# Attention stage: the output norm moved to ScalarE a tile at a time, and VectorE's jobs in another order

### What does this kernel compute?

```
xn = layernorm(x)
X = heads(lrelu(xn @ W_lin + b_lin)); q = heads(lrelu(xn @ W_q)); k = heads(lrelu(xn @ W_k))
adj_h = adj[:, None] * sigmoid(einsum('bhxd,bhyd->bhxy', q, k) * hd ** -0.5)
deg = sum(adj_h, -1); dis = where(deg > 0, deg ** -0.5, 0)
Y = einsum('bhxy,bhyd->bhxd', dis[..., :, None] * adj_h * dis[..., None, :], X)
x = x + (Y - mean(Y)) * rsqrt(var(Y) + 1e-5) * ln_g + ln_b
```

### What does the change do?

ScalarE applies mean and inverse deviation to Y, a tile of 128 rows at a time, in steps 10 to 14 (`Y_BY_ACT`), with an offset that GpSimd forms; VectorE multiplies by the gain and adds the rest in one pass each, the latter at the first step of the next graph, and the store and the reload of R follow it. VectorE's jobs of a step stand ahead of the step's product instead of behind it; the input norm is applied at step 7 instead of 4; the statistics are taken in two halves of four tiles; the leak of X is one pass. The transposes of Y go to M at steps 4 and 5. GpSimd issues the gathers in other portions.

```diff
+    def half_stats(self, dve, x, part):
+        for t in part:
+            dve.bn_stats(self.st[:, t, :], x[:, t, :])
...
+    def offset(self, pool, shift, i, u, ready):
+        pool.wait_ge(self.rstd_ready, i + 1)
+        pool.tensor_tensor(shift[:, :], self.mean[u][:, :], self.rstd[u][:, :], ALU.mult).then_inc(ready, 1)
...
-SIDE = {0: ("k1", 0), 1: ("q1", 0), 2: ("deg1", -1), 3: ("y0", -2), 5: ("y1", -2), 6: ("x0", 0), 7: ("x1", 0),
-        8: ("xn0", 1), 9: ("xn1", 1), 10: ("deg0", 0), 11: ("q0", 1), 13: ("k0", 1)}
+AHEAD = {1: 1, 2: 4}
+AFTER_DEGREES = {0: ("k1", 0), 1: ("q1", 0), 2: ("deg1", -1), 6: ("x0", 0), 7: ("x1", 0), 10: ("deg0", 0), 11: ("q0", 1), 13: ("k0", 1)}
+AFTER_PRODUCTS = {4: ("y0", -2), 5: ("y1", -2), 9: ("xn0", 1), 10: ("xn1", 1)}
+Y_BY_ACT = {10: range(1), 11: range(1, 2), 12: range(2, 5), 13: range(5, 6), 14: range(6, T)}
...
+def tail_of(i, n):
+    if (i, n) == (B, STEPS - 1):
+        return B - 2
+    return i - 3 if n == 0 and 0 <= i - 3 < B - 2 else None
...
+            def store_Y(i):
+                sp.wait_ge(out_ready, i + 1)
+                sp.dma_start(tiled(x_out[i]), Y[:, :, :]).then_inc(stored, 16)
...
-                    if n == 2 and is_graph(i - 2) and i - 2 < B - 1:
-                        wait(sp, out_ready, i - 2)
+                    if n == 2 and 0 <= i - 3 < B - 2:
+                        store_Y(i - 3)
+                    if n == 2 and 0 <= i - 2 < B - 1:
                         sp.dma_start(R[:, :, :], tiled(kept[i - 2])).then_inc(r_loaded, 16)
                     if n == 11 and is_graph(i + 2):
                         load_x(i + 2)
                     if n == 11 and i + 2 == B:
...
-                gather(i + 2, range(1 if i == 1 else 4))
+                ahead = AHEAD.get(i, 7)
+                gather(i + 2, range(ahead))
...
-                gather(i + 2, range(4, 16))
+                gather(i + 2, range(ahead, 12))
                 if is_graph(i - 2) and i - 2 < B - 1:
                     norm_y.power(pool, power, i - 2, i % 2)
+                    wait(pool, yn_ready, i - 2)
+                    norm_y.offset(pool, yshift, i - 2, i % 2, yshift_ready)
+                gather(i + 2, range(12, 16))
...
-                    behind = side_job(*divmod(g - 1, STEPS)) if g > 0 else None
-                    if behind and not in_quarters(behind[0]):
-                        side(*behind)
+                    job = after_products(i, n)
+                    if job:
+                        side(*job)
                     if is_graph(i):
                         scores(i, n)
                     if g >= 2 and is_graph((g - 2) // STEPS):
                         degrees(*divmod(g - 2, STEPS))
-                    job = side_job(i, n)
-                    if job and in_quarters(job[0]):
+                    job = after_degrees(i, n)
+                    if job:
                         side(*job)
...
+            def normalise_Y(i, part):
+                act.wait_ge(yshift_ready, i + 1)
+                for t in part:
+                    ins = act.activation(Y[:, t, :], Y[:, t, :], ACT.Identity, bias=yshift[:, t:t + 1],
+                                         scale=norm_y.rstd[i % 2][:, t:t + 1])
+                if T - 1 in part:
+                    ins.then_inc(yn_ready, 1)
...
+                    if 2 <= i <= B and n in Y_BY_ACT:
+                        normalise_Y(i - 2, Y_BY_ACT[n])
...
+            def measure_x(i):
+                wait_x(i)
+                norm_in.half_stats(dve, X, range(4))
...
+            def measure_y(i):
+                dve.wait_ge(side_free, full["y0", i])
+                norm_y.half_stats(dve, Y, range(4))
             def stats_y(i):
                 dve.wait_ge(side_free, full["y1", i])
-                norm_y.stats(dve, Y, i, i % 2)
-            def gain_Y(i, half):
-                for t in range(4 * half, 4 * half + 4):
-                    ins = dve.scalar_tensor_tensor(out=Y[:, t, :], in0=Y[:, t, :], scalar=norm_y.mean[i % 2][:, t:t + 1],
-                                                   in1=gain[:, :], op0=ALU.subtract, op1=ALU.mult)
-                ins.then_inc(yg_ready, 1)
+                norm_y.stats(dve, Y, i, i % 2, range(4, T), -1)
+            def gain_Y(i):
+                dve.wait_ge(yn_ready, i + 1)
+                dve.tensor_tensor(Y[:, :, :], Y[:, :, :], gain[:, :].unsqueeze(1).to_broadcast([P, T, D]), ALU.mult).then_inc(yg_ready, 1)
             def finish(i):
-                dve.wait_ge(yg_ready, NH * i + NH)
+                dve.wait_ge(yg_ready, i + 1)
                 dve.wait_ge(shifted, i + 1)
-                dve.wait_ge(norm_y.rstd_ready, i + 1)
-                for t in range(T):
-                    ins = dve.scalar_tensor_tensor(out=Y[:, t, :], in0=Y[:, t, :], scalar=norm_y.rstd[i % 2][:, t:t + 1],
-                                                   in1=R[:, t, :], op0=ALU.mult, op1=ALU.add)
-                ins.then_inc(out_ready, 1)
+                dve.tensor_tensor(Y[:, :, :], Y[:, :, :], R[:, :, :], ALU.add).then_inc(out_ready, 1)
...
+            def leak_X(i):
+                dve.wait_ge(side_free, full["x1", i])
+                chain.step(leak(flat(XR[:, :, :])))
...
             for i in range(B + 2):
+                y = i - 2 if 0 <= i - 2 < B - 1 else None
                 for n in range(STEPS):
+                    if n == 15 and is_graph(i):
+                        scale_X(i, 0)
+                    if n == 15 and y is not None:
+                        gain_Y(y)
+                    if tail_of(i, n) is not None:
+                        finish(tail_of(i, n))
+                    if n == 0 and i == 2:
+                        add_x(3)
+                    if n == 1 and is_graph(i):
+                        leak_qk(K, i, "k1")
                     if n == 2 and is_graph(i - 1):
                         read_degrees(i - 1, 1)
+                    if n == 2 and is_graph(i):
+                        leak_qk(Q, i, "q1")
+                    if n == 3 and 2 <= i < B:
+                        stats_x(i + 1)
+                    if n == 4 and y is not None:
+                        scale_Y(y, 0)
+                    if n == 4 and is_graph(i - 1):
+                        scale_X(i - 1, 1)
+                    if n == 5 and y is not None:
+                        scale_Y(y, 1)
+                        measure_y(y)
                     if n in (6, 7) and is_graph(i):
-                        make_X(i, n - 6)
+                        add_bias(i, n - 6)
+                    if n == 7 and 2 <= i < B - 1:
+                        apply_x(i + 1)
+                    if n == 7 and i + 1 == B:
+                        apply_next()
+                    if n == 8 and y is not None:
+                        stats_y(y)
+                    if n == 9 and y is not None:
+                        shift_R(y)
+                    if n == 8 and i + 1 == B:
+                        fold_weights()
                     if n == 10 and is_graph(i):
                         read_degrees(i, 0)
-                    if n == 1 and is_graph(i):
-                        leak_qk(K, i, "k1")
+                    if n == 11 and is_graph(i):
+                        leak_X(i)
+                    if n == 12 and is_graph(i + 1):
+                        leak_qk(Q, i + 1, "q0")
+                    if n == (15 if i == 1 else 12) and DVE_SUMS <= i + 2 < B:
+                        add_pair(i + 2)
+                    if n == 13 and i > 1 and i + 2 < B:
+                        add_x(i + 2)
+                    if n == 13 and i + 1 == B:
+                        read_fold()
+                    if n == 14 and is_graph(i + 1):
+                        leak_qk(K, i + 1, "k0")
+                    if n == 14 and DVE_SUMS < i + 2 <= B:
+                        measure_x(i + 2)
                     if is_graph(i):
                         multiply(STEPS * i + n)
-                    if n in (3, 5) and is_graph(i - 2) and i - 2 < B - 1:
-                        scale_Y(i - 2, n // 4)
-                    if n == 4 and is_graph(i - 1):
-                        scale_X(i - 1, 1)
-                    if n == stats_step(i) and i < B:
+                    if i < len(STATS_AT) and n == STATS_AT[i]:
                         stats_x(i + 1)
-                    if n == 2 and is_graph(i):
-                        leak_qk(Q, i, "q1")
-                    if n == (stats_step(i) + 2 if i < len(STATS_AT) else 4) and is_graph(i + 1):
+                    if i < len(STATS_AT) and n == STATS_AT[i] + 2:
                         apply_x(i + 1)
-                    if n == 4 and i + 1 == B:
-                        apply_next()
-                    if n == 7 and i + 1 == B:
-                        fold_weights()
-                    if n == 12 and i + 1 == B:
-                        read_fold()
-                    if n == 5 and is_graph(i - 2) and i - 2 < B - 1:
-                        shift_R(i - 2)
```

(78 more changed lines are left out.)

### What does the profiler show before the change?

One profiled execution on the slowest core, in us unless ns is written; L12 is line 12 of the kernel. 1 busy time (PEld: TensorE's weight loads), 2 busy tenths in 40 slices (PEclk: granted clock), 3 DMA queues, 4 the chain that ended last, 5 costly groups with the idle time before them and its releaser, 6 DMA issues. The chain is left out here.

```text
span 1525.4 us, 27015 instructions
## 1 busy us (share of the span) xinstructions
PE 1381.5 (91%) x9990; PEld 814.6 (53%) x9990; DVE 996.9 (65%) x2209; ACT 751.4 (49%) x1189; POOL 658.6 (43%) x487
## 2 busy tenths in 40 slices
PE   4999999669999999987888999989999788999998
PEld 2455555448999999763222222222323366773488
DVE  2467777442333333237888999999999599976732
ACT  3365655523444444424655556556555367874110
POOL 1117776740000000165868675865322389981000
PEclk9999999889999999999999999999999999999999
DMA  9747737235777777444333344343332231004024
GB/s 292 266 168 278 259 120 231 89 105 153 231 230 228 228 235 229 143 132 140 119 107 117 110 120 139 103 127 116 106 110 77 65 100 42 15 1 91 1 85 139
DMA packets 207607, 215.39 MB, mean 141 GB/s; under 512 B 23269, under 2 KB 164709, under 8 KB 207476
## 3 DMA queue, kind: packets, MB, share of 16 engines
q1 hardware_dynamic: 199284, 196.81, 42.2%
q0 software_dynamic: 8192, 16.86, 3.6%
HBM read 168.54 MB, written 45.07 MB: 140 GB/s over the span
## 5 line engine op out<-in xcount | busy, mean ns | idle before, releaser
L1421 ACT ACTIVATE c_AH<-c_S 128x2048 f32<-128x2048 f32 x128 | 240.7, 1880 | 193.7 <-PE c_S L1310 179.8
L1451 DVE TENSOR_TENSOR c_AH<-c_AH,c_A 128x2048 f32<-128x2048 f32 x128 | 292.3, 2287 | 26.6 <-ACT c_AH L1421 22.1
L1254 POOL DMA_INDIRECT G<-ys,slots x102 | 182.4, 1788 | 90.1 <-DVE x L1461 61.5
L817 ACT ACTIVATE a_A<-a_DG,a_A 128x256 f32<-128x256 f32 (+1 forms) x192 | 93.6, 527 | 239.6 <-PE a_DG L684 193.8
L537 POOL DMA_INDIRECT rows<-a_S,a_slots x128 | 133.6, 1044 | 56.3 <-issue 39.3
L564 POOL DMA_INDIRECT a_A<-ys,slots x16 | 16.2, 1016 | 308.7 <-DMA ys<-a_A 304.1
L1337 PE MATMUL c_DG<-c_AH,c_ones 128*32 128x512 f32 x1024 | 138.1, 612 | 8.3 <-DVE c_AH L1451 8.2
L1310 PE MATMUL c_S<-c_Q,c_K 32*128 32x512 f32 x928 | 132.3, 639 | 14.3 <-DVE c_K L1547 5.8
L1323 PE MATMUL c_YA<-c_AH,c_XT 128*32 128x512 f32 x1024 | 136.4, 594 | 8.4 <-DVE c_XT L1515 8.4
L655 PE MATMUL a_AG<-a_A,x 128*128 128x512 f32 x256 | 114.1, 599 | 5.1 <-DVE a_Z L898 3.8
L697 PE MATMUL a_AG<-a_A 128*128 128x128 f32 x848 | 105.2, 278 | 4.7 <-issue 4.6
(11 more groups left out here) (392 smaller groups left out, 2530.6 us busy)
## 6 DMA issues: line engine op xcount, KB each, us to landing
a_A<-in_dram SPq DMA_DIRECT2D x72, 578.0 KB, 3.9
a_A<-in_dram SPq DMA_DIRECT2D x32, 1024.0 KB
c_A<-in_dram SPq DMA_DIRECT2D x128, 256.0 KB
a_A<-rows SPq DMA_DIRECT2D x71, 129.0 KB, 3.2
ys<-a_A SPq DMA_DIRECT2D x71, 128.0 KB, 2.5
a_X<-in_dram SPq DMA_DIRECT2D x8, 512.0 KB
a_R<-in_dram SPq DMA_DIRECT2D x8, 512.0 KB
stream<-a_R SPq DMA_DIRECT2D x8, 512.0 KB
```

What stands on the lines that cost most here:

```text
L817: act.activation(hT[g % 2][:, f, 0:size(g)], up_bank(g, f)[:, 0:size(g)], ACT.Gelu, bias=w_of(g)[:, F_N + f:F_N + f + 1]).then_inc(h_ready, 1)
L1254: pool.indirect_dma_start(Gt[k][:, t, :], None, ys, bass.IndirectOffsetOnAxis(ap=slots[:, k, T * i + t:T * i + t + 1], axis=0), bounds_che ...
L1421: act.activation(AH[g % UNITS][:, :, :], S[:, :, :], ACT.Sigmoid, scale=HD ** -0.5).then_inc(att_ready, 1)
L1451: dve.tensor_tensor(ah[:, :, :], ah[:, :, :], A[g % ADJ_BUFS][:, :].unsqueeze(1).to_broadcast([P, HEADS, HALF]), ALU.mult).then_inc(ah_dve, 1)
```

### What were the times without the change?

| | us |
|---|---|
| median of 3 runs (lowest, highest) | 1530.57 (1526.31, 1532.04) |
| the profiled execution: its time, its span | 1527.13, 1525.4 |
| busy in the span: TensorE, VectorE, ScalarE, GpSimd | 1381.5, 996.9, 751.4, 658.6 |
| first and last product with the adjacency start at | 700.5, 1178.5 |

### What happened to the run time?

New time over old: 1.0045, so close to no change.

The changed kernel takes 1537.26 us (median of 42 runs, 1528.0 to 1548.35) against 1530.29 us before (42 runs, 1524.66 to 1542.6): a ratio of 1.0045, 95% interval 1.0029 to 1.0060. It is slower by about 7 us.

What follows compares the result with a forecast made beforehand. It took TensorE and VectorE as both nearly full, with TensorE's gaps ending on VectorE and its own order the next limit. 1530.6 - 17 + 3 = 1516.6; it predicted 1517 us, between 1501 and 1531.

Steps and rivals of the forecast that it cites:

- TensorE's three waits for VectorE: Attention stage, 760 to 1120 us: waits for scaled X 6.4, leaked K 5.8, Y 5.7 us; 17 of 17.9 us expected back.
- a net 14 us: Whole kernel: 17 us of TensorE's waits regained, less about 3 us for a longer stage end, from 1530.6 to 1516.6 us.
- VectorE gets 2 us lighter per graph: Output norm on VectorE: subtract-and-gain and closing instructions, 4.4 us a graph, become two passes of 1.22 us each.
- TensorE's own order becomes the limit: Attention stage: with VectorE 2 us lighter per graph and its three releases earlier, TensorE's order was to set the pace.
- What the moved jobs wait for is finished before that step's sigmoid, so the move itself adds no wait.: VectorE's jobs moved ahead of the step's product, where it would otherwise wait for the sigmoid: no added wait claimed.
- The strongest way to a slower kernel: Step 12: VectorE's pair sum waits 4 us for late gathers in five graphs; about 1540 us; chance of slower 0.12.
- The end of the stage gets 3 us longer.: Attention stage's end: statistics, power, offset, ScalarE passes, gain and closing sum follow one another, adding about 3 us, an estimate.

### Why was the prediction wrong?

The main cause of the loss is the place of four gathers in GpSimd's order. The change puts them behind the output norm's power and offset; VectorE's sum of the gathered rows, now ahead of the product of step 12, waits 4.5 to 4.7 us for them in each of four graphs, and TensorE then waits 3.5 us and runs on at a lower clock. A steady graph, measured from one such sum to the next, takes 61.8 us with the change as it is and took 61.3 us before. With these gathers left out it takes 57.2 us. With two of the four issued ahead of the power, and nothing else altered, it takes 59.4 us. With all of them ahead of it (ScalarE's passes start a step later there, and three of VectorE's jobs of graph 1 are moved) it takes 57.2 us as well. So the rest of the change is worth 4.1 us a steady graph, and the gathers take back 4.6. VectorE has nothing to absorb the wait with: it is busy 53.8 of 60 us in the changed kernel, and 58.4 us without these gathers.

- *TensorE's three waits for VectorE (for scaled X, for K, for Y), 17.9 us, come back almost whole.* Right in mechanism: they fell to 3.3 us. Wrong in size: with all gathers ahead the kernel took 1516.06 us, 10.2 us under the kernel before on the same chip (1526.25 us), where a net 14 us was forecast; that this time is so near the forecast 1516.6 us is luck, since the kernel before was 4 us quicker there. The stage, from VectorE's first product with the adjacency to the next stage's first maximum, fell from 505.7 to 495.4 us, and 10.0 us of that lie in the three distances between the last four sums. Nor were those waits a bound: a steady graph held 3.5 us of them (1.07 for X, 1.15 for Y, 1.32 for K) and gained 4.1.
- *VectorE gets 2 us lighter per graph.* Right: its two passes measured 2.4 us against 4.4.
- *TensorE's own order becomes the limit.* Not shown: without the late gathers TensorE is busy 58.0 and VectorE 58.4 of 60 us, so both are full.
- *What the moved jobs wait for is finished before that step's sigmoid, so the move itself adds no wait.* This step failed. It held for the jobs that read TensorE's side results. It did not hold for two that depend on GpSimd: the sum of the gathered pair (18.2 us of waits in four graphs) and, in graph 1, the scaling of X, which waited 10.5 us for the power of the degrees and left TensorE idle for 9.0 us where it had been 2.8 us. The producer's new order decided this more than the job's new place: with the same four gathers late in the kernel before, where the sum stands behind the product, the time rose as well, from 1526.25 to 1534.10 us. No run put the sum of the changed kernel behind the product.
- *The strongest way to a slower kernel: the last four gathers make the pair's sum wait 4 us in each of five graphs, the 17 us are lost, about 1540 us.* This is what happened, in four graphs and not five: 4.5 to 4.7 us each, 1537.26 us. The prediction had the mechanism, and its 1540 us were not added up (1516.6 us and five waits of 4 us make 1536.6 us); it gave this a chance that was too small. The trace of the kernel before could have settled it. There the output norm's power ended at 923.7 us and the sum of the pair stood at 929.6 us; four gathers of 1.79 us, the mean before, and 1.7 us to landing do not fit in between, and the offset (1.7 us) comes on top. With four gathers fewer ahead of it the power does end earlier, at 920.9 us in the changed kernel, but the offset ends at 922.8 us.
- *The end of the stage gets 3 us longer.* Wrong, but small: from the last product to the first maximum of the next stage it is 26.3 us, 27.7 before.

Moving the three jobs of graph 1 (the scaling of X and the two sums of x) behind the first product of graph 2, alone, gave 1531.47 us, but TensorE's gap only went from 9.0 to 7.5 us, since the power on GpSimd came even later, by 3.7 us from the start of the stage. How much graph 1 costs by itself is not settled.

Not settled either: the medians differ by 7.0 us, the two traces of this stage only by 3.7 us. The changed kernel's executions had granted clocks from 0.967 (1545.79 to 1548.35 us) to 0.981 (1529.71 us) over the whole span, which would fit gaps that cost more clock in some executions, but no run here separates that.

### What carries over to other kernels?

When a job is moved, look up the producer of each of its inputs on the engine that makes it, in that engine's new order. On an engine that runs in order, a new job put in the middle delays everything behind it; add up the time from there to the consumer's place before trusting that there is slack. If the waiting engine is nearly full, as VectorE was here with 57 of 60 us, its wait goes into the period almost whole: 4.6 us of 4.6 where the waiting job stood ahead of the product, 1.2 to 2.5 us of 2.3 to 2.5 where it stood behind it. If the rival in a forecast can be priced from rows already at hand, price it before setting its chance.

### What did the runs show of the hardware?

GpSimd's indirect gathers mostly took longer while VectorE ran its product with the adjacency: 2.96 and 3.11 us during VectorE's products, 1.01 us each during its 4.66 us of idle time, 1.02 us for each of the three that start from 810.90 to 813.55 us while VectorE stood idle in graph 1; the mean was 1997 ns, 1788 ns before. A busy VectorE alone does not do it: in the kernel before a gather at 837.76 us, all of it under the input norm's pass with one large input tile, took 1.02 us. Nor does every product: a gather at 904.11 us that overlapped the first 0.97 us of one took 1.01 us. A wait of VectorE thus shortens itself, and filling its idle time can make the gathers later: with the three jobs of graph 1 moved, two gathers of 1.02 us became 2.84 and 2.92 us. No run isolates the cause. The Trainium skill (GPSIMD Engine Reference, 1. Specifications) says that GpSimd's SBUF interfaces are shared with VectorE and contend with its instructions that have two SBUF inputs; the product with the adjacency is such an instruction, so the trace agrees, but for gathers like the one at 904.11 us.

A gap of 3.6 us on TensorE was followed by slow matmuls: in the 5 us behind it the mean granted clock was 0.66, so it ran partly at the lower of its two levels of 1.2 and 2.4 GHz, and eight matmuls took 1.95 us instead of 1.04. Without the late gathers there was no such gap between 880 and 940 us and the clock was 1.00, and with gaps of 1.1 to 1.2 us (two of the four gathers late) it was 1.00 as well. That the lower clock lengthened a steady graph is not shown: the graph lost 4.6 us, no more than VectorE's wait.
